# All chunk states made ahead of the scores, and a chunk's cross and 16 heads as one row, in a batched LM tower

### Which function is being tuned?

```python
def tok(x, W, lora_A, lora_B):                 # x (8, 512) token ids, W (50257, 256)
    return W[x] + einsum('dr,rbs->bsd', lora_B, lora_A[:, x]) * 2.0

def attn(y, W_Q, W_K, W_V, W_O):               # 16 heads, q and k one number per head, V 64 wide
    q = tanh(einsum('btd,hdo->btho', y, W_Q)) * (PI / 4)
    k = tanh(einsum('btd,hdo->btho', y, W_K)) * (PI / 4)
    V = einsum('btd,hde->bthe', y, W_V)
    num = cos(q) * cumsum(cos(k) * V, axis=1) + sin(q) * cumsum(sin(k) * V, axis=1)
    den = cos(q) * cumsum(cos(k), axis=1) + sin(q) * cumsum(sin(k), axis=1) + 1e-6
    return einsum('deh,bthe->btd', W_O, num / den)

def ffn(y, W, b, lora_down, lora_up, down_aux, up_aux):
    return y @ W.T + b + y @ (up_aux @ (lora_up @ (lora_down @ down_aux))).T

h = tok(x, ...)
h = h + attn(layernorm(h), ...)
h = h + ffn(layernorm(h), ...)
```

### What does the change do?

The states of chunks 0 to 2 are made in one block of 24 matmuls at the head of the batch (`states`), then masked in one VectorE operation, summed in two and split into parts in one ScalarE and one VectorE operation, all ahead of the first masks of the batch (in the first batch, behind them). A chunk now runs its two `cross` and its four `attend` groups with nothing between them; the four scores matmuls of the next chunk and the filling (`fill` in place of `between`) follow. The VectorE and ScalarE orders are changed to match; the feed-forward addition of the previous batch's first half is put behind chunk 2's work, ahead of chunk 3's subtractions (`heads_lo`). The states' PSUM lies in banks 1 and 2, of which bank 1 also holds heads, so the states wait for the last subtraction of the previous batch. In the diff, removed lines of `between` and of VectorE's order are cut, as they stand above.

```diff
@@ -148,9 +145,9 @@
         q_group = sb("q_group", [P, G, T], F32R)
         q_head = sb("q_head", [P, HG, T], F32R)
         wts = sb("wts", [P, 2, H, P])
-        st_mask = sb("st_mask", [P, HG, E])
-        st_hi = sb("st_hi", [P, HG * E], F32R)
-        st = sb("st", [P, HG * E], F32R)
+        st_mask = sb("st_mask", [P, C - 1, HG * E])
+        st_hi = sb("st_hi", [P, C - 1, HG * E], F32R)
+        st = sb("st", [P, C - 1, HG * E], F32R)
         at_hi, at_lo = (sb(f"at_{n}", [P, PAIRS, C, P], F32R) for n in ("hi", "lo"))
         outb = sb("outb", [P, 2, C, D])
 
@@ -168,8 +165,9 @@
 
         def third_ps(n):
             return ps[:, 3 + (1 + n) % 2, 0:THIRD]
-        state_ps = ps[:, 2, 0:HG * E]
-        sums_ps = ps[:, 2, HG * E:HG * E + C * H * FEAT]
+        state_ps = ps[:, 1:3, :].rearrange("p a n -> p (a n)")[:, HG * E:C * HG * E]\
+            .rearrange("p (c n) -> p c n", n=HG * E)
+        sums_ps = ps[:, 5, 0:C * H * FEAT]
 
...
@@ -508,26 +507,30 @@
 
                 if c > 0:
                     pe.wait_ge(s_atlo, done(b, 2 * C, 2 * c - 1 + half))
-                    if half == 0:
-                        pe.wait_ge(s_st, done(b, C - 1, c))
                     if (c, half) == (1, 0):
+                        pe.wait_ge(s_st, done(b, 1, 1))
                         pe.wait_ge(s_qgrp, done(b, 1, 1))
                     for i in range(2):
-                        last = mm(heads_ps[:, 4 * half + i:4 * half + 4:2, :], st[:, i * P:(i + 1) * P],
+                        last = mm(heads_ps[:, 4 * half + i:4 * half + 4:2, :], st[:, c - 1, i * P:(i + 1) * P],
                                   q_group[:, 2 * half:2 * half + 2, c * P:(c + 1) * P], start=(i == 0), stop=False)
                     if half == 1:
                         last.then_inc(s_cross, 1)
-                elif b.reg is not None or b.fixed > 0:
-                    pe.wait_ge(s_atlo, done(b + -1, 2 * C, 2 * C - 1 + half))
-
-            def state(b, c):
-
-                if c > 0:
-                    pe.wait_ge(s_stm, done(b, C - 1, c))
-                for g in range(G):
-                    last = mm(state_ps[32 * g:32 * (g + 1), :], k_rep[:, c, 32 * g:32 * (g + 1)],
-                              V[:, c, g * HG * E:(g + 1) * HG * E], start=(c == 0), stop=True,
-                              tile_position=(0, 32 * g))
+                else:
+                    pe.wait_ge(s_stm, done(b, 1, 1))
+                    if half == 0 and b.fixed > 0:
+                        pe.wait_ge(s_atlo, done(b + -1, 2 * C, 2 * C))
+
+            def states(b):
+
+                if b.fixed == 0:
+                    pe.wait_ge(s_vev, C + 2 * (C - 1))
+                else:
+                    pe.wait_ge(s_atlo, done(b + -1, 2 * C, 2 * C))
+                for c in range(C - 1):
+                    for g in range(G):
+                        last = mm(state_ps[32 * g:32 * (g + 1), c, :], k_rep[:, c, 32 * g:32 * (g + 1)],
+                                  V[:, c, g * HG * E:(g + 1) * HG * E], start=True, stop=True,
+                                  tile_position=(0, 32 * g))
                 last.then_inc(s_stmm, 1)
 
...
@@ -588,27 +591,35 @@
                 qkv(b0, n)
             ff_sums()
 
...
+            def fill(b, c, i, first, last):
 
                 prev, nxt = b + -1, b + 1
...
+                if last:
+                    if (c, i) == (0, 0):
                         do_turn_y(1, prev, 0)
...
+                    if (c, i) == (0, 1):
                         do_turn_y(1, prev, 1)
...
+                    if (c, i) == (0, 3):
                         do_ffn(prev, 0)
...
+                    if c > 0 and i in (1, 3):
+                        half = 2 * (c - 1) + i // 2
+                        out_proj(b, half * PAIRS // 2, (half + 1) * PAIRS // 2)
+                    if (c, i) == (1, 3):
+                        do_ffn(prev, 1)
+                    return
+                if c < C - 1 and i > 0:
+                    if (c, i) == (0, 2):
+                        do_turn_y(0, nxt, 1)
+                    if (c, i) == (2, 2) and not first:
+                        do_turn_y(1, prev, 1)
+                    qkv(nxt, 3 * c + i - 1)
+                if not first:
+                    if (c, i) == (1, 3):
+                        do_turn_y(1, prev, 0)
+                    if (c, i) == (2, 3):
+                        do_ffn(prev, 0)
+                    if (c, i) == (3, 3):
+                        do_ffn(prev, 1)
 
             def run(b, first, last):
...
@@ -631,6 +642,8 @@
                 step(0)
                 k_sums(b)
                 turn_k(b)
+                if not first:
+                    states(b)
                 step(1)
...
@@ -643,24 +656,23 @@
                 weights(b, 0, 0)
                 weights(b, 0, 1)
                 step(5)
+                weights(b, 0, 2)
+                step(6)
+                weights(b, 0, 3)
+                if first:
+                    states(b)
+                step(7)
+                if not last:
+                    do_turn_y(0, nxt, 0)
                 for c in range(C):
-                    cross(b, c, 0)
                     for half in range(2):
-                        for i in range(2):
-                            if half == 0:
-                                weights(b, c, 2 + i)
-                            elif c < C - 1:
-                                weights(b, c + 1, i)
-                        if c == 0:
-                            step(6 + half)
-                        between(b, c, 2 * half, first, last)
-                        for g in (2 * half, 2 * half + 1):
-                            attend(b, c, g)
-                        if half == 0:
-                            if c < C - 1:
-                                state(b, c)
-                            cross(b, c, 1)
-                        between(b, c, 2 * half + 1, first, last)
+                        cross(b, c, half)
+                    for g in range(G):
+                        attend(b, c, g)
+                    for i in range(G):
+                        if c < C - 1:
+                            weights(b, c + 1, i)
+                        fill(b, c, i, first, last)
                 if not last:
                     misc_read.clear()
...
@@ -743,9 +755,9 @@
                 c = tiles(b, pair, which == 1)
                 copy(hi[:, :, c.start * P:c.stop * P], turned_part(which, b, c)).then_inc(s_yhi[which], 1)
 
-            def state_hi(b, c):
-                act.wait_ge(s_stm, done(b, C - 1, c + 1))
-                copy(st_hi[:, :], st_mask[:, :, :].rearrange("p h e -> p (h e)")).then_inc(s_sthi, 1)
+            def states_hi(b):
+                act.wait_ge(s_stsum, done(b, 1, 1))
+                copy(st_hi[:, :, :], st_mask[:, :, :]).then_inc(s_sthi, 1)
 
             def heads_hi(b, c, half):
                 act.wait_ge(s_at, done(b, C * G, c * G + 2 * half + 2))
@@ -801,41 +813,43 @@
                 left(2)
                 k_groups(b)
                 left(3, 4)
-                q_groups(b)
-                left(5)
+                if not first:
+                    states_hi(b)
+                if not first:
+                    q_groups(b)
+                left(5, 6, 7)
...
@@ -949,17 +963,23 @@
                 tt(wts[:, c % 2, g * HG:(g + 1) * HG, :], ps[:, 5 + n % 2, :].rearrange("p (h t) -> p h t", t=P),
                    causal.unsqueeze(1).to_broadcast([P, HG, P]), ALU.mult).then_inc(s_wts, 1)
 
-            def mask_state(b, c):
-
-                dve.wait_ge(s_stmm, done(b, C - 1, c + 1))
-                tt(st_mask[:, :, :], state_ps.rearrange("p (h e) -> p h e", e=E),
-                   cst[:, C_HEAD:C_HEAD + HG].unsqueeze(2).to_broadcast([P, HG, E]), ALU.mult).then_inc(s_stm, 1)
-
-            def state_to_stack(b, c):
-                if c > 0:
-                    dve.wait_ge(s_cross, done(b, C - 1, c))
-                dve.wait_ge(s_sthi, done(b, C - 1, c + 1))
-                stack(st[:, :], st_hi[:, :], st_mask[:, :, :].rearrange("p h e -> p (h e)"), lo_k).then_inc(s_st, 1)
+            def sum_states(b):
+
+                dve.wait_ge(s_stmm, done(b, 1, 1))
+                tt(st_mask[:, :, :].rearrange("p c (h e) -> p c h e", e=E),
+                   state_ps.rearrange("p c (h e) -> p c h e", e=E),
+                   cst[:, C_HEAD:C_HEAD + HG].unsqueeze(1).unsqueeze(3).to_broadcast([P, C - 1, HG, E]),
+                   ALU.mult).then_inc(s_stm, 1)
+                dve.wait_ge(s_stm, done(b, 1, 1))
+                tt(st_mask[:, 1, :], st_mask[:, 1, :], st_mask[:, 0, :], ALU.add).then_inc(s_stsum1, 1)
+                dve.wait_ge(s_stsum1, done(b, 1, 1))
+                tt(st_mask[:, 2, :], st_mask[:, 2, :], st_mask[:, 1, :], ALU.add).then_inc(s_stsum, 1)
+
+            def states_to_stack(b, first):
+                if not first:
+                    dve.wait_ge(s_cross, done(b + -1, C - 1, C - 1))
```

(197 more changed lines are left out.)

### Where does the old version spend its time?

The page is one execution under the profiler, slowest core; times in us unless marked ns, Lnnn a source line. Parts: engine busy times, 40 slices in busy tenths (PEclk is TensorE's granted clock), DMA queues, the critical chain, the costliest instruction groups (busy, mean ns, idle before and its releaser), DMA issues.

```text
span 409.4 us, 8680 instructions
## 1 busy us (share of the span) xinstructions
PE 389.5 (95%) x3296; PEld 337.9 (83%) x3296; DVE 285.0 (70%) x593; ACT 193.3 (47%) x386; POOL 86.9 (21%) x137
## 2 busy tenths in 40 slices
PE   3759999999999999999999999999999999999995
PEld 1358778988899788998899888998889888997894
DVE  3576878578838786478847886479756788267773
ACT  2046766544455345464456345454546445452230
POOL 5610040004400043004400053003410013000242
PEclk9969999999999999999999999999999999999999
DMA  5600010001010020100110010100101000100002
GB/s 194 197 11 2 2 54 2 2 0 41 16 52 2 2 55 0 53 2 26 28 39 14 2 54 2 51 2 12 45 0 53 2 0 2 53 1 2 2 2 102
DMA packets 8274, 12.04 MB, mean 29 GB/s; under 512 B 1050, under 2 KB 6960, under 8 KB 8240
## 3 DMA queue, kind: packets, MB, share of 16 engines
q1 hardware_dynamic: 6288, 5.94, 4.3%
q0 software_dynamic: 1536, 4.33, 3.6%
q10 hardware_dynamic: 416, 1.28, 1.0%
HBM read 7.36 MB, written 4.19 MB: 28 GB/s over the span
## 4 chain that ended last, share of the span: by engine, by line
PE 94%; DVE 2%; ACT 2%; DMA 1%; issue 1%; SPq 0%; ACTq 0%; DVEq 0%
PE ps L369 88%; PE ps L433 4%; PE ps L395 2%; ACT k_group L684 1%; DMA h<-in_ua_t 1%; DVE V L1002 1%; DVE y_lo L886 1%; ACT y_hi L684 0%; DVE h L867 0%; ACT L760 0%; DVE wqkv_lo L996 0%; SPq L259 0%; PE ps L400 0%; ACT h L684 0%; ACT round_hi L684 0%
## 5 line engine op out<-in xcount | busy, mean ns | idle before, releaser
L949 DVE TENSOR_TENSOR wts<-ps,cst 128x512 f32<-128x512 f32 x128 | 82.1, 683 | 6.8 <-PE ps L369 5.7
L684 ACT ACTIVATE at_hi<-ps 128x512 fp32r<-128x512 f32 x64 | 38.3, 598 | 75.6 <-PE ps L369 75.6
L369 PE MATMUL ps<-wo_hi,at_hi 128*128 128x256 f32 x256 | 73.7, 288 | 0.0
L369 PE MATMUL ps<-wo_lo,at_hi 128*128 128x256 f32 x256 | 72.2, 282 | 0.0
L369 PE MATMUL ps<-wo_hi,at_lo 128*128 128x256 f32 x256 | 71.9, 281 | 0.0
L323 POOL TENSOR_TENSOR ln_ve<-ln_mv,cst 128x2 f32<-128x2 f32 (+1 forms) x33 | 6.4, 193 | 301.6 <-DVE ln_mv L879 274.9
L369 PE MATMUL ps<-wts,V 128*64 128x128 f32 x1024 | 70.0, 279 | 0.0
L369 PE MATMUL ps<-wqkv_hi,y_hi 128*128 128x352 f32 x192 | 67.1, 350 | 3.0 <-DVE wqkv_lo L996 2.6
L369 PEld LDWEIGHTS ps<-wts,V 128*64 128x64 f32 x1024 | 54.6, 136 | 16.0 <-issue 11.3
L369 PE MATMUL ps<-wqkv_lo,y_hi 128*128 128x352 f32 x192 | 62.3, 324 | 0.0
L369 PE MATMUL ps<-wqkv_hi,y_lo 128*128 128x352 f32 x192 | 62.1, 324 | 0.0
(11 more groups left out here) (85 smaller groups left out, 619.8 us busy)
## 6 DMA issues: line engine op xcount, KB each, us to landing
out_h<-outb SPq DMA_DIRECT2D x7, 512.0 KB, 2.8
V<-in_wqkv ACTq DMA_DIRECT2D x1, 1056.0 KB, 5.5
outb<-in_wo SPq DMA_DIRECT2D x1, 1024.0 KB, 8.2
emb<-in_table,idx_cur POOLq DMA_INDIRECT x32, 2.8
raw_ff<-in_wff SPq DMA_DIRECT2D x1, 256.0 KB, 2.9
out_h<-outb SPq DMA_DIRECT2D x1, 256.0 KB, 2.1
out_h<-outb SPq DMA_DIRECT2D x2, 128.0 KB, 1.7
cst<-in_consts ACTq DMA_DIRECT2D x1, 198.5 KB, 2.6
```

The costliest lines, as they stand in the source:

```text
L369: return nc.tensor.matmul(*args, skip_group_check=True, **kw)
L684: return nc.scalar.activation(dst, src, ACT.Copy)
L949: tt(wts[:, c % 2, g * HG:(g + 1) * HG, :], ps[:, 5 + n % 2, :].rearrange("p (h t) -> p h t", t=P), causal.unsqueeze(1).to_broadcast([P, H ...
```

### What were the times without the change?

| | |
|---|---|
| time, median of 3 | 411.49 us (411.45 to 411.81) |
| profiled execution, its own time | 411.27 us |
| its span | 409.4 us |
| TensorE matmul busy | 389.5 us, 95% |
| TensorE weight loads busy | 337.9 us, 83% |
| VectorE busy | 285.0 us, 70% |
| ScalarE busy | 193.3 us, 47% |
| GpSimd busy | 86.9 us, 21% |
| chain of waits that ended last | TensorE 94%, VectorE 2%, ScalarE 2% |
| one middle batch, 212.70 to 260.10 | TensorE busy 47.39 of 47.40 us, VectorE 33.92 |

### What did the forecast say?

TensorE was taken to set the end, busy 389.5 of 409.4 us. From 411.5 us, 16 of gain came off and 12 of waiting (10 over the batches, 2 more in the last) went on: 407.5 us, range 400.5 to 413.

### Faster or slower?

| | before | after |
|---|---|---|
| time, median | 411.59 us (411.45 to 411.81) | 418.49 us (417.11 to 419.29) |
| profiled execution, its own time | 411.27 us | 417.82 us |
| its span | 409.4 us | 416.0 us |

The account below looks back on a forecast made before the run.

Parts of the forecast that it names:

- a gross gain of 2.0 us per batch: Attention and state matmuls on TensorE: fewer array-shape changes save 11 us and 5 us, 16 us in all.
- a wait of 1.3 us per batch behind chunk 0's row: Third scores matmul waits for chunk 1's first mask behind VectorE's queue, 10.3 against 9.1 us; 10 us in all.
- 2 us more in the last batch: Last batch: 2 us more waiting, as it has no projections of a next batch to fill with.
- the forecast had put 1.1: State matmuls: all 24 of a batch in one place take 1.1 us instead of 1.7, 5 us gained in all.
- the terms per batch: Every batch: the shape-change gain, 16 us in all, against 1.3 us of waiting each, 10 us in all.
- The strongest other side: VectorE's backlog lasts into chunks 1 and 2; TensorE waits 2.5 us per batch, 416 us; chance of any slower result 0.22.

### Why the forecast of a gain was wrong

**What was forecast and what came.** The forecast was 407.5 us, 1% faster than the 411.5 before; measured were 418.5. It rested on three terms: a gross gain of 2.0 us per batch from fewer changes of array shape, a wait of 1.3 us per batch behind chunk 0's row, and 2 us more in the last batch. For the first batch it set nothing of its own.

**In the middle batches the first two terms held as a difference, partly by luck.** A middle batch became 0.78 us shorter (46.86 to 46.08), where 2.0 less 1.3, so 0.7, had been worked out. Both terms had been sized about half a microsecond too high, and the two errors cancel: the wait was 0.74 us and not 1.3, so the gross gain was about 1.5 us and not 2.0. A row of 32 attention matmuls takes 1.89 us to the next start where two blocks took 2.06, which is 0.7 us per batch. The states take 1.44 us where three blocks took 1.71; the forecast had put 1.1. The other 0.6 us of the gain lie, it seems, in the matmuls in front of and behind the removed blocks; they were not added up, so this is not shown. The Trainium skill, page "TensorEngine Tiling (Array Packing)", section "Key Properties", says that changing the tiling mode drains TensorE; the first matmul behind a block, 0.43 us instead of 0.32 in the kernel before, fits this.

**The step that failed is the term for the last batch: 2 us were set, and it cost 8.8.** Less the gain of 0.7 us per batch, the forecast made this batch 1.3 us longer; from its running sums of the key features to the end it became 8.8 us longer (52.65 to 61.47). The only reason given for the 2 us was that this batch has no projections of a next batch to fill with. The forecast did not follow the new order of ScalarE's and GpSimd's instructions. The main cause of the slower time is the new order of the last batch: with that batch alone put back to the order of before, and everything else as changed, the kernel took 409.4 us, 9.1 less than the changed kernel and less than the kernel before (ratio 0.9956, 0.9939 to 0.9973).

**About half of it is one copy on ScalarE.** The copy of h1 into h2 (the batch's embedded tokens, into a buffer that the previous batch still reads) waits for GpSimd's bias addition of the previous batch. The change put it ahead of chunk 1's evictions of heads, so ScalarE stood idle for 7.07 us, VectorE for 5.12 us behind it, and TensorE's scores matmuls waited 2.83 and 0.69 us for masks. With the copy alone moved behind those two evictions the kernel took 414.1 us, 4.4 less, and both waits were gone; in the two profiles the last batch differs by 3.6 us, about the two waits. TensorE was recorded as waiting for a VectorE mask, and that is one step of the chain: ScalarE was waiting for GpSimd. The Trainium skill, page "PSUM — Partial Sum Buffer", section "Engine vs sequencer instructions", calls the queues of ScalarE, VectorE and GpSimd strict FIFO; the trace agrees, with heads ready by about 380 us and evicted at 383.44, right behind the copy.

**The other half is that the previous batch's feed-forward work was pulled into chunk 0.** Its two turns share one PSUM bank, so the second waited 1.91 us until VectorE had emptied it, and the product another 1.15 us. With that work back in chunks 1 to 3 (the copy goes back with it), but the rows of 16 heads kept, the kernel took 410.4 us, 8.1 less than the changed one and 3.7 less than with the copy alone moved (4.4 in the last batch of the two profiles). So the rows themselves cost little: without any filling in chunk 0 they left waits of 1.2 us, and the last batch was 0.8 us longer than in the kernel before, near the 1.3 that the forecast had for it. Putting the halves of before back as well gave 1.0 us more by the medians and 0.3 us in the last batch of the two profiles.

**The clock adds to it.** Behind the waits TensorE's granted clock fell to 0.5, its level of 1.2 GHz, for some 3 us, which cost 1.5 us in the changed kernel's profile, and again for its last six products, 0.7 us; the forecast had no such term. The idea that the clock would stay up once the copy was moved was wrong: it fell behind the remaining 1.91 us wait in that run and cost about 2.3 us there.

**The first batch lost 2.5 us, where the terms per batch gave a gain of 0.7.** (It lost 3.8 in a profile in which the clock fell behind its first wait.) This is the second step that failed: the forecast took this batch for one like the others. There the changed order puts ScalarE's split of the states and the copies into q_group (0.84 and 2.53 us) between the projections and chunk 0's evictions, and TensorE waited 2.3 us for a mask behind it. Behind chunk 2's row it waited another 0.9 us, with ScalarE's copies of weights (1.91 and 0.63 us) in front of the evictions; no run moved those. With the copies into q_group back at their old place the kernel took 416.7 us and the first wait fell to 1.2 us, but the state matmuls then waited 0.8 us for ScalarE's evictions, and batch 1 came only 0.2 us earlier. What would give the 2.5 us back is open.

**The strongest other side that the forecast named** was VectorE's backlog lasting into chunks 1 and 2, 2.5 us of waiting in every batch and 416 us. The sign was right and the reason was not: every middle batch waited 0.74 us, in chunk 0 alone.

### What carries over to other kernels?

Where a change gives the first or last iteration an order of its own, write down for that iteration what stands in front of each eviction on every in-order engine, and what that waits for: one copy that waits for GpSimd cost about as much here (4.4 us) as the change gained in six batches (4.7 us). A wait in the trace that another engine ends should be followed one step further, to the idle time in front of that engine's own instruction. And a gain per iteration has to be set against the iterations that lack the filling it relies on: here 0.8 us six times against 8.8 us in the last batch and 2.5 in the first.

### What did the runs show of the hardware?

TensorE's clock fell at different moments in runs that had the same waits up to there. In the first batch, TensorE waits 2.27 us for a mask in the changed kernel and in the run with the last batch alone in the order of before; from 54 to 58 us the granted clock was 1.00 in the first profile and 0.65 in the second, and the second reached batch 1's running sums 1.3 us later. In the last batch, behind 1.91 us of idle time that ended at 374.1, the changed kernel's profile kept the full clock up to 387, through three more waits; in the run with the copy moved it was 0.53 in 374 to 376, and in the run with q_group moved 0.94 there and 0.50 in 376 to 378.

Executions of one kernel with such waits spread by up to 3.3 us here: 417.11 to 419.29 us for the changed kernel, 412.78 to 416.10 with the copy moved, 409.51 to 411.60 with the feed-forward work late. The changed kernel's times follow the mean granted clock (417.11 us at 0.987, 417.82 at 0.982, 419.16 and 419.29 at 0.970), but a fall need not cost its time. With q_group moved, 0.987 and 0.977 gave 416.6 and 416.8 us: in its profile the slow products of 376 to 379 us ran ahead of the wait for the copy, which was 1.54 us there and 2.83 in the changed kernel. A small difference between two kernels that both have such waits should be read with this spread beside it.
